# Loading the features first, copying the edge rows from GpSimd, and counting destinations by signs on ScalarE in a graph network kernel

**Profile.** The page is one execution under the profiler, slowest core; times in us unless marked ns, Lnnn a source line. Parts: engine busy times, 40 slices in busy tenths (PEclk is TensorE's granted clock), DMA queues, the critical chain, the costliest instruction groups (busy, mean ns, idle before and its releaser), DMA issues. The chain is left out here.

```text
span 10753.2 us, 142745 instructions
## 1 busy us (share of the span) xinstructions
PE 7486.8 (70%) x30911; PEld 5303.4 (49%) x30912; DVE 6013.2 (56%) x14161; ACT 3160.0 (29%) x9318; POOL 5095.6 (47%) x5011
## 2 busy tenths in 40 slices
PE   0254888888888577777775779986776777663294
PEld 0112555555555455665564346654555555553163
DVE  2796444444444466666663333337888888875313
ACT  0001555555555100000000212214555555541021
POOL 0001666666666677777773000006777777760000
PEclk9566999999999799999998889989999999996597
DMA  5112555555555566666667211025556666663202
GB/s 206 49 40 76 179 181 184 179 181 179 181 181 183 176 206 206 207 206 206 205 207 175 94 60 36 27 66 190 188 188 191 189 191 193 191 161 113 93 31 85
DMA packets 765476, 1634.96 MB, mean 152 GB/s; under 512 B 227278, under 2 KB 423232, under 8 KB 712760
## 3 DMA queue, kind: packets, MB, share of 16 engines
q0 software_dynamic: 241296, 667.87, 20.8%
q1 hardware_dynamic: 457661, 701.68, 19.5%
q10 hardware_dynamic: 66448, 264.59, 6.4%
HBM read 1058.26 MB, written 604.22 MB: 155 GB/s over the span
## 5 line engine op out<-in xcount | busy, mean ns | idle before, releaser
L1719 POOL DMA_INDIRECT msg_got<-up,msg_index x1664 | 1822.8, 1095 | 2032.9 <-DVE msg_index L1731 1536.2
L841 POOL DMA_INDIRECT sent_rows<-exp_second_half x1664 | 1621.6, 975 | 1970.5 <-ACT exp_second_half L1000 1519.9
L1230 POOL DMA_INDIRECT pair_got<-feat_in,pair_index x1664 | 1641.5, 986 | 553.8 <-issue 460.0
L1817 PE MATMUL psum<-msg_first,msg_same 128*128 128x256 f32 x3328 | 1097.8, 413 | 719.8 <-DVE msg_second L1756 695.6
L1798 ACT ACTIVATE msg_xsh<-msg_got,msg_row 128x64 f32<-128x64 f32 x4992 | 1237.0, 334 | 1149.6 <-DMA msg_got<-up,msg_index 1106.8
L1306 PE MATMUL psum<-pair_got,pair_pick_in 128*128 128x256 f32 x3328 | 873.3, 408 | 545.5 <-DMA pair_got<-feat_in,pair_index 544.6
L1817 PEld LDWEIGHTS psum<-msg_first,msg_same 128*128 128x128 f32 x3328 | 639.3, 202 | 966.2 <-DVE msg_acc L1763 816.6
L1817 PE MATMUL psum<-msg_second,msg_same 128*128 128x256 f32 x3328 | 1052.0, 399 | 0.0
L1306 PEld LDWEIGHTS psum<-pair_got,pair_pick_in 128*128 128x128 f32 x3328 | 635.3, 199 | 762.2 <-DMA pair_got<-feat_in,pair_index 681.8
L544 DVE TENSOR_TENSOR exp_first_half<-psum,exp_second_half 125x512 f32<-125x512 f32 x800 | 553.1, 691 | 717.8 <-PE psum L468 712.8
L1103 PE MATMUL psum<-exp_fo,exp_second_half 128*128 x3328 | 930.2, 405 | 31.7 <-issue 19.3
(11 more groups left out here) (374 smaller groups left out, 11415.1 us busy)
## 6 DMA issues: line engine op xcount, KB each, us to landing
pair_sent<-sent_rows SPq DMA_DIRECT2D x208, 1056.0 KB, 5.3
msg_row<-edge_w SPq DMA_DIRECT2D x832, 264.0 KB, 3.1
edge_w<-exp_first_half ACTq DMA_DIRECT2D x200, 1031.2 KB
sent_rows<-exp_zero SPq DMA_DIRECT2D x101, 264.0 KB, 4.5
sent_rows<-exp_second_half POOLq DMA_INDIRECT x1664
pair_got<-feat_in,pair_index POOLq DMA_INDIRECT x1664, 3.9
msg_got<-up,msg_index POOLq DMA_INDIRECT x1664, 3.2
rows_dst<-in_edge_rows SPq DMA_DIRECT2D x4, 4687.5 KB, 56.7
```

The source lines that it names most:

```text
L841: nc.gpsimd.indirect_dma_start(out=sent_rows[:, :], out_offset=bass.IndirectOffsetOnAxis(ap=place_i[:, h % RECS, c:c + 1], axis=0), in_=ou ...
L1230: nc.gpsimd.indirect_dma_start(out=got[:, QUAD * h + c, :], out_offset=None, in_=feat_in[:, :], in_offset=bass.IndirectOffsetOnAxis(ap=ind ...
L1719: nc.gpsimd.indirect_dma_start(out=got[:, QUAD * h + c, :], out_offset=None, in_=table[:, :], in_offset=bass.IndirectOffsetOnAxis(ap=index ...
L1817: ins = nc.tensor.matmul(K.ps[(2 * h + p) % 8][:, 0:DIM], same[:, h % 2, c, :], terms.rearrange("p k d -> p (k d)"), start=(n == 0 and k = ...
```

**Timings so far.**

| | us |
|---|---|
| median of 3 runs | 10777.22 |
| lowest and highest | 10766.27 and 10777.97 |
| the profiled execution | 10754.92 |
| its span | 10753.2 |
| VectorE busy in the first 100 us of it | 5.07 |
| VectorE busy from 600 to 700 us | 98.57 |

**Task.**

```python
x = layernorm(x)                                  # each row of 256
mean, var = jnp.mean(x, axis=0), jnp.var(x, axis=0)
h = (x - mean) * jax.lax.rsqrt(var + 1e-5) * gamma + beta
feat_in  = h @ W_in  + b_in
feat_out = h @ W_out + b_out
a_in  = jax.ops.segment_sum(feat_in[src]  * iw[:, None], dst, num_segments=N)
a_out = jax.ops.segment_sum(feat_out[dst] * ow[:, None], src, num_segments=N)
```

**Modification.**

- The features are loaded in the intake stage, from ScalarE's queue, into a buffer that now spans all three stages; GpSimd waits for them and then issues the copy of the edge rows, each quarter of it cut into 400 pieces and not 16.
- VectorE counts 12 of the 49 source tiles, then takes the column mean away in 7 blocks, then counts the other 37. A count waits for the one before it through VectorE's own semaphore only; TensorE no longer starts it.
- The destinations are counted on ScalarE: for each tile, the sum of Sign(destination - limit) over the 1,600 edges of a partition, after the squares of the column norm. VectorE takes differences of the sums and halves them.
- The tables go through two pairs of PSUM banks in turn.
- The biases of the projection, one row each, are added by a third product on TensorE; ScalarE, not VectorE, moves the projected tiles out of PSUM. The keys of the sources are not computed a second time.

The diff, cut to its core (a move of lines into `totals_on_vector`, names of buffers and semaphores, and signatures are left out):

```diff
+    def count_buckets(self, dve, low, high):
+        nc, K, W = self.nc, self.K, self.work
+        if low == 0:
+            nc.vector.tensor_scalar(W.mask[:, :], W.key[:, :], K.count[0:EP, 0:1], None, ALU.is_equal, ALU.add,
+                                    accum_out=self.counts[:, 0:1]).then_inc(self.counted, 1)
+        with dve.Fori(max(low, 1), high) as b:
+            dve.wait_ge(self.counted, b)
             nc.vector.tensor_scalar(W.mask[:, :], W.key[:, :], K.count[0:EP, bass.ds(b, 1)], None, ALU.is_equal,
                                     ALU.add, accum_out=self.counts[:, bass.ds(b, 1)]).then_inc(self.counted, 1)
+    def signs_on_scalar(self, act, values, limits, junk, signs, signed):
+        nc = self.nc
+        nc.scalar.activation(junk, values, ACT.Sign, bias=limits[0:EP, 0:1], accum_out=signs[:, 0:1]).then_inc(signed, 1)
+        with act.Fori(1, TILES) as b:
+            act.wait_ge(signed, b)
+            nc.scalar.activation(junk, values, ACT.Sign, bias=limits[0:EP, bass.ds(b, 1)],
+                                 accum_out=signs[:, bass.ds(b, 1)]).then_inc(signed, 1)
+    def counts_from_signs(self, dve, signs, signed):
+        nc = self.nc
+        link = self.link = Chain(dve, self.step)
+        dve.wait_ge(signed, TILES)
+        link(nc.vector.tensor_tensor(self.counts[:, :], signs[:, 0:TILES], signs[:, 1:TILES + 1], ALU.subtract))
+        nc.vector.tensor_scalar(self.counts[:, :], self.counts[:, :], 0.5, None, ALU.mult).then_inc(self.counted, TILES)
...
-            row = K.row[side]
-            ins = nc.vector.tensor_scalar(K.tab[row:row + 1, here], K.ps[3][row:row + 1, 0:PART], float(TILES - 1),
+            row, ended, slack = K.row[side], K.ps[3 - 3 * (n % 2)], K.ps[4 - 3 * (n % 2)]
+            ins = nc.vector.tensor_scalar(K.tab[row:row + 1, here], ended[row:row + 1, 0:PART], float(TILES - 1),
...
-        pe.sem_inc(self.counted, 1)
-        pe.wait_ge(self.counted, TILES + 1)
+        pe.wait_ge(self.counted, TILES)
...
-            if n:
-                pe.wait_ge(self.step, 8 + n * per)
+            if n > 1:
+                pe.wait_ge(self.step, self.LINKS[self.side] + 1 + (n - 1) * per)
             here = slice(n * PART, (n + 1) * PART)
-            nc.tensor.matmul(K.ps[3][:, 0:PART], K.ones[0:TILES, :], W.ended[:, here], start=True, stop=True)
-            nc.tensor.matmul(K.ps[4][:, 0:PART], self.slack_wide[:, :], W.ended[:, here], start=True,
+            ended, slack = K.ps[3 - 3 * (n % 2)], K.ps[4 - 3 * (n % 2)]
+            nc.tensor.matmul(ended[:, 0:PART], K.ones[0:TILES, :], W.ended[:, here], start=True, stop=True)
+            nc.tensor.matmul(slack[:, 0:PART], self.slack_wide[:, :], W.ended[:, here], start=True,
...
-        flat = lambda t: t[here, :].rearrange("(p r) w -> p (r w)", p=16)
+        flat = lambda t: t[here, :].rearrange("(p r) w -> p (r w)", p=400)
...
-            copy_rows(sp, A["edge_rows"], rows_dst, EDGES, rows_copied)
             sp.wait_ge(flat_copied, 64)
+        @block.scalar
+        def _(act):
+            act.dma_start(y[:, 0:TILES - 1, :], tiles_of(A["x"][0:full, :])).then_inc(x_loaded, 16)
+            act.wait_ge(x_cleared, 1)
+            act.dma_start(y[0:TAIL, TILES - 1, :], A["x"][full:NODES, :]).then_inc(x_loaded, 16)
         @block.vector
         def _(dve):
+            nc.vector.memset(y[:, TILES - 1, :], 0.0).then_inc(x_cleared, 1)
...
+            pool.wait_ge(x_loaded, 32)
+            copy_rows(pool, A["edge_rows"], rows_dst, EDGES, rows_copied)
...
-        b = s.sb("pr_b", [P, 2 * DIM])
+        b = s.sb("pr_b", [1, 2 * DIM])
         hT = s.sb("pr_hT", [P, 2, 2, P])
+        limits, signs = s.sb("limits", [EP, TILES]), s.sb("signs", [EP, TILES + 1])
+        fo_row = fo[0:EP, :, :].rearrange("p t d -> p (t d)")
+        dst_f, junk = fo_row[:, 0:EC], fo_row[:, EC:2 * EC]
...
+        SOME = 12
...
-            dve.wait_ge(x_loaded, 64)
+            dve.wait_ge(x_loaded, 32)
             with dve.Fori(0, BLOCKS) as i:
                 norm.on_vector(dve, i, lambda j: y[:, i * BT + j, :])
             dve.wait_ge(edges_loaded, 64)
-            to_src.count_on_vector(dve, src_i)
+            nc.vector.tensor_copy(dst_f, dst_i).then_inc(dst_ready, 1)
+            to_src.count_on_vector(dve, src_i, SOME)
+            dve.wait_ge(sums, 1)
+            link(TS(mean[:, :], K.ps[6][:, 0:DIM], 1.0 / NODES, None, ALU.mult))
+            for n in range(BLOCKS):
+                TT(y[:, n * BT:(n + 1) * BT, :], y[:, n * BT:(n + 1) * BT, :], bc(mean[:, :].unsqueeze(1), [P, BT, DIM]),
+                   ALU.subtract).then_inc(centred, 1)
+            to_src.count_buckets(dve, SOME, TILES)
+            to_src.totals_on_vector(dve)
             to_src.tables_on_vector(dve)
             to_src.tails_on_vector(dve, tails_ready)
-            dve.wait_ge(sums, 1)
-            link(TS(mean[:, :], K.ps[6][:, 0:DIM], 1.0 / NODES, None, ALU.mult))
-            TT(y[:, :, :], y[:, :, :], bc(mean[:, :].unsqueeze(1), [P, TILES, DIM]), ALU.subtract).then_inc(centred, 1)
-            to_dst.count_on_vector(dve, dst_i)
+            to_dst.counts_from_signs(dve, signs, signed)
+            to_dst.totals_on_vector(dve)
             to_dst.tables_on_vector(dve)
             dve.wait_ge(col_sd, 1)
+            dve.wait_ge(gb_loaded, 32)
             link(nc.vector.reciprocal(gain[:, :], gain[:, :]))
             link(TT(gain[:, :], gain[:, :], gam[:, :], ALU.mult))
             link(TT(y[:, :, :], y[:, :, :], bc(gain[:, :].unsqueeze(1), [P, TILES, DIM]), ALU.mult))
             TT(y[:, :, :], y[:, :, :], bc(bet[:, :].unsqueeze(1), [P, TILES, DIM]), ALU.add).then_inc(h_ready, 1)
             order = Chain(dve, step, link.n)
-            order(TS(W.key_i, src_i, 7, None, ALU.arith_shift_right))
-            order(nc.vector.tensor_copy(W.key, W.key_i))
-            dve.wait_ge(w_loaded, 64)
-            def project(t):
-                dve.wait_ge(product, t + 1)
-                if t >= 4:
-                    dve.wait_ge(fi_written[t % 4], 16 * (t // 4))
-                ps = K.ps[6 + t % 2]
-                TT(fo[:, t, :], ps[:, DIM:], b[:, DIM:], ALU.add)
-                TT(fi[:, t % 4, :], ps[:, 0:DIM], b[:, 0:DIM], ALU.add).then_inc(f_ready, 1)
-            to_src.rank_on_vector(dve, project)
+            to_src.rank_on_vector(dve)
             place = W.spare.bitcast(I32)
...
             dve.wait_ge(h_written, 16)
+            dve.wait_ge(transposed, TILES)
...
-            full = (TILES - 1) * P
-            act.wait_ge(x_cleared, 1)
-            act.dma_start(y[:, 0:TILES - 1, :], tiles_of(A["x"][0:full, :])).then_inc(x_loaded, 16)
-            act.dma_start(y[0:TAIL, TILES - 1, :], A["x"][full:NODES, :]).then_inc(x_loaded, 16)
-            act.dma_start(gam[:, :], row_bc(A["L0_gnn_gamma"])).then_inc(x_loaded, 16)
-            act.dma_start(bet[:, :], row_bc(A["L0_gnn_beta"])).then_inc(x_loaded, 16)
+            act.dma_start(gam[:, :], row_bc(A["L0_gnn_gamma"])).then_inc(gb_loaded, 16)
+            act.dma_start(bet[:, :], row_bc(A["L0_gnn_beta"])).then_inc(gb_loaded, 16)
             for n, (wn, bn) in enumerate((("L0_gnn_W_in", "L0_gnn_b_in"), ("L0_gnn_W_out", "L0_gnn_b_out"))):
                 act.dma_start(w[:, :, n * DIM:(n + 1) * DIM], A[wn].rearrange("(k p) n -> p k n", p=P)).then_inc(w_loaded, 16)
-                act.dma_start(b[:, n * DIM:(n + 1) * DIM], row_bc(A[bn])).then_inc(w_loaded, 16)
+                act.dma_start(b[:, n * DIM:(n + 1) * DIM], A[bn].rearrange("(a d) -> a d", a=1)).then_inc(w_loaded, 16)
             with act.Fori(0, BLOCKS) as i:
                 norm.on_scalar(act, i)
-            act.wait_ge(centred, 1)
-            with act.Fori(0, (TILES - 1) // 2) as i:
-                for k in range(2):
-                    act.wait_ge(used, 2 * i + k + 1)
-                    nc.scalar.activation(sq[:, k, :], y[:, 2 * i + k, :], ACT.Square).then_inc(squared, 1)
-            act.wait_ge(used, TILES)
-            nc.scalar.activation(sq[:, 0, :], y[:, TILES - 1, :], ACT.Square).then_inc(squared, 1)
+            for t in range(TILES):
+                if t % BT == 0:
+                    act.wait_ge(centred, t // BT + 1)
+                if t >= 2:
+                    act.wait_ge(used, t - 1)
+                nc.scalar.activation(sq[:, t % 2, :], y[:, t, :], ACT.Square).then_inc(squared, 1)
+            act.wait_ge(dst_ready, 1)
+            to_dst.signs_on_scalar(act, dst_f, limits, junk, signs, signed)
             act.wait_ge(squares, 1)
             nc.scalar.activation(gain[:, :], K.ps[7][:, 0:DIM], ACT.Sqrt, bias=K.eps[:, :],
                                  scale=1.0 / NODES).then_inc(col_sd, 1)
             act.wait_ge(h_ready, 1)
             act.dma_start(tiles_of(h), y[:, :, :]).then_inc(h_written, 16)
+            def evict(t):
+                act.wait_ge(product, t + 1)
+                if t >= 4:
+                    act.wait_ge(fi_written[t % 4], 16 * (t // 4))
```

(75 more changed lines are left out.)

**Outcome.** Run time went down by 2.2%.

| | before | after |
|---|---|---|
| median, us | 10776.52 (4 runs) | 10540.12 (4 runs) |
| lowest to highest, us | 10766.27 to 10777.97 | 10519.74 to 10573.15 |
| first norm instruction, us | 169.76 | 119.80 |
| first pass over the edges on VectorE, us | 211.74 | 161.81 |
| ranks begin, us | 562.42 | 361.23 |

The ratio is 0.9784, 95% interval 0.9768 to 0.98: the change saves 236 us, 58 less than the 294 forecast. The rows from the two traces add up: 50.0 us by the start of the norm, nothing in the norm (42.0 us in both), 151.3 us from its end to the ranks, 30.7 us in the ranks, and -0.2 us from there to the edge loop's first row, 231.7 us in all.

The account below looks back on a forecast made before the run. VectorE's serial chain before the edge loop, near 1,000 us, was taken to hold all savings: 104 + 150 + 40 = 294 us, from 10777 to 10483 us, range 10,435 to 10,535; what follows should stay.

Parts of the forecast that it names:

- The features, loaded first, put the norm at 66 us, 104 us earlier: Start of VectorE's chain: features loaded ahead of the edge rows, norm starting at 66 us instead of 169.76, 104 us saved.
- 35 us for the features at 321 GB/s: Feature load at the start: 6.1 MB, with some 5 MB of indices beside it, taking about 35 us.
- Net 150 us from the norm to the normalised features: VectorE's 348 us stretch: half of 98 counts and most of 53 us sequencer waits go; 150 us saved net.
- bound: 1.9 us: Destination counting on ScalarE: each of 49 sign passes costs at most 1.9 us, scaled from 587 ns for 500 elements.
- forecast: about 10: After the source tables: sign passes end shortly later, so VectorE waits about 10 us.
- Some 40 us in the rank loop, from two additions that leave it: Rank loop on VectorE: two projection additions leave, 20.8 us for one, some 40 us with the other.
- The projection itself stayed hidden, as forecast: Rank loop: bias product and three ScalarE copies a tile, about 5 us, stay under a rank step's 6.5 us.
- The way to the slower side, a copy that crawls until the edge loop waits for it: Row copy with GpSimd-written descriptors delays the edge loop beyond its old start; about 10,850 us; chance of slower 0.03.

**What held of the prediction, and where it missed.**

The change made the kernel 2.2% faster (ratio 0.9784, 0.9768 to 0.98) because it shortens a serial chain on VectorE that must end before the edge loop can start: the loop's first row goes out at 783.9 us and not at 1015.6 us. The largest part, 151 us, lies between the row norm and the ranks, and the sign counting on ScalarE is the largest piece of that: with the destinations counted on VectorE again, and with them the keys of the sources computed a second time (2 us), the kernel took 10642 us rather than 10540, and the loop started 88 us later. The other pieces (the features loaded first, 50 us; the 53 us that counts had waited for TensorE's sequencer; the 31 us of the ranks) are read from the two traces and were not tried alone. The forecast was 10483 us; the miss is 57 us.

- *The features, loaded first, put the norm at 66 us, 104 us earlier.* This is the term that failed, 50 us measured for 104 forecast: the norm started at 119.8 us. Two waits were left out. First, the prediction let the stage change follow the copy's issue on GpSimd; it follows the copy's landing. The features were there at 53 us, the issue took 2.3 us, and the stage began at 118.5 us, after the copy had landed at about 113 us. The DRAIN with which GpSimd ends its part of the stage ran from 54.3 to 113.8 us, 59.5 us; with half of the copy it took 32.0 us, and SyncE's behind the same issues took 0.4 us. With the copy issued by SyncE at the same point the norm started at 66.0 us, and with half of it left to GpSimd's next stage that stage began at 90.7 us. Second, the prediction had no wait between the norm and the first pass over the edges, which needs the sources and destinations (loaded with two columns of weights, 3.1 MB). In the changed kernel that held (they landed at 150 us, and the norm ended at 161.8 us), but only because the first hold kept the norm until the copy was done. With the copy issued by GpSimd after the stage change the norm ran from 52.0 to 94 us, and then VectorE waited 45.6 us for these loads, which shared the transfer engines with the copy. That kernel took 10527 us: with the first hold taken away alone, the edge loop started 22 us earlier. With the copy made to wait for the index loads as well, the loop started at 717.2 us, 67 us earlier than in the changed kernel, and the time was 10492 us, 295 us below the kernel before in the same session. So what was missed is the place of the copy, by both ways in which it holds the chain. That these 295 us come so near the 294 forecast is in part chance: there the norm started at 52.8 us, 13 us before the forecast, and the ranks gave 9 us less.
- *35 us for the features at 321 GB/s.* They took until 53 us: in the last 18 us the engines moved only 26 to 109 GB/s, and why is not shown. The issue of their last 106 rows stood 43.7 us in ScalarE's queue, though the copy had not begun; so the 111 us that this issue had stood before were not due to the edge rows alone, as the prediction has it (there the copy had landed at 84.6 us, and the issue stood until 150.7 us). The copy waits for them, so its hold ended that much later; without the hold the norm started at 52.0 us, still ahead of the 66 forecast.
- *Net 150 us from the norm to the normalised features.* From the first pass over the edges to the ranks it took 199.4 us rather than 350.7, 151.3 us less. The parts that the rows show held as well: no count waited for TensorE, a sign pass took 1.63 us with 0.19 us to read its sum (bound: 1.9 us), and VectorE waited 16.3 us for the last sign (forecast: about 10).
- *Some 40 us in the rank loop, from two additions that leave it.* It was 30.7 us, from 356.3 to 325.6 us: this term was mis-sized too. Summing the two additions' busy times (41 us) overstated what they occupied, since they overlap: from the start of the first to the next rank step the trace of before has 0.67 us, 33 us for 49 tiles. The projection itself stayed hidden, as forecast: TensorE was done with it before 580 us, and the ranks ended at 686.8 us.
- *The way to the slower side, a copy that crawls until the edge loop waits for it:* it did not come about; the copy landed at 113 us, 59 us after its issue.

The 18.75 MB took 58.8 us when GpSimd issued them and 62.2 us when SyncE did, both from about 54 us on, and GpSimd's issues took 2.3 us. What cost time was that the stage's end waited for GpSimd's copy to land.

**What to carry to other kernels.**

Before a large background copy is moved to another engine, look at what that engine must finish before the next barrier: here the same copy let the next stage begin at 65 us from SyncE and at 118 us from GpSimd, whose DRAIN lasted until the copy had landed. Then look at what is loaded beside the copy, and let it wait for the small loads that the critical chain needs next: in the kernel with the copy moved into the next stage, one changed wait on GpSimd brought the edge loop's start from 761.6 to 717.2 us (ratio to before 0.9771 and 0.9721). And a removed hold is only worth what the next hold leaves: with the copy moved out of the first stage, 68 us at the norm became 22 us at the first pass over the edges.

**What the hardware showed.**

- Cutting each quarter of the copy into 400 pieces and not 16 did not change its packets: the transfer records show 320 packets of 60,000 bytes before and after, and the four issues themselves carry 80 pieces of that size each in either kernel. Before, they ran from 12.4 to 84.6 us among the other transfers; after, from 54.4 to 113.2 us. The page "DMA: Bandwidth & Descriptors" of the Trainium skill says, under "Queues, rings and completion order", that an engine goes round its queues packet by packet. That agrees with the index loads' slow progress beside a copy that GpSimd had issued: 179 pieces of 6,400 bytes in the 70 us from their issue to the copy's end, and 500 in 31 us without it.
- TensorE's granted clock was higher where its work was bunched. With the projection bunched, the stretch from 380 to 480 us had PE busy 95.52 us at 0.91 of full speed (2.4 GHz), and the stretch from 580 to 680 us, with nothing to do, 0.50 (1.2 GHz). Idle time alone does not tell the clock, though: in the first 160 us of this trace, with PE busy 0.59 us, the rows show 1.00. Before, with the products spread over the rank loop (PE busy 54 to 56 us in 100 us), it was 0.60 to 0.67, and a product of 512 columns took 1030 ns rather than 638. The windows of the changed kernel (stretch, length, busy of PE, weight loads, VectorE, ScalarE, GpSimd, clock, transfer share, GB/s):

```profile
380.00:480.00 100.00, 95.52 (x226) 34.28 (x225) 98.44 (x46) 26.21 (x84) 0.00 (x0) 0.91 0.19 67
480.00:580.00 100.00, 51.82 (x130) 18.41 (x128) 98.40 (x47) 15.35 (x49) 0.00 (x0) 0.77 0.07 24
580.00:680.00 100.00, 0.00 (x0) 0.00 (x0) 98.44 (x46) 0.00 (x0) 0.00 (x0) 0.50 0.00 0
```

- What follows the edge loop's first row is the same program in all these kernels, yet it took 9738 us in the trace of before, 9787 in that of after, and 9756 to 9804 in those of the experiments. What makes it vary by 0.7% was not looked into; it is why differences under some 20 us are read here from the head of the traces and not from the medians.
